# A graph attention layer, twice: the work behind each layer with nodes on partitions instead of channels

## The chip, the cores and the metric

The kernel runs on one core of a Trainium2 chip. The metric is the device time of one execution in microseconds (us). TensorE, VectorE (DVE in the profile), ScalarE (ACT), GpSimd (POOL) and SyncE (SP) run side by side, each through its own list of instructions, and wait for one another by semaphores only. SP here only starts DMA transfers.

## The reference, cut to what matters

There are 12,500 nodes with 96 channels and 400,000 edges, sorted by target. `h = relu(layernorm(x))` goes through two graph attention layers with a normalisation over all nodes behind each, and both x and h are added at the end:

```
def gat(x, W, a_src, a_dst, b):            # src, dst: the edges and a loop at every node
    h = x @ W.T
    e = leaky((h @ a_src)[src] + (h @ a_dst)[dst], 0.2)
    ex = exp(e - segment_max(e, dst)[dst])
    alpha = ex / segment_sum(ex, dst)[dst]
    return segment_sum(h[src] * alpha[:, None], dst) + b
def graph_norm(x, weight, bias, mean_scale):
    xc = x - mean_scale * mean(x, axis=0)
    return weight * xc * rsqrt(mean(xc * xc, axis=0) + 1e-5) + bias
hin = relu(layernorm(x))
h = leaky(graph_norm(gat(hin, W1, ...)), 0.01)
h = graph_norm(gat(h, W2, ...))
out = x + leaky(h + hin, 0.01)
```

## The kernel before, in words

The nodes go in 25 windows of 500 (`NW`, `WIN`). A window lies in one of two ways: with nodes on partitions it is 125 partitions of 4 nodes with 96 channels each (`BLOCK`, `BPW`, `C`); with channels on partitions it is 96 partitions of 500 nodes. The kernel has these stages.

- First table. x is loaded with nodes on partitions in five pieces of five windows (L465) and normalised by VectorE and ScalarE (L1846 to L1867). For every window TensorE turns the four blocks (L1329), ScalarE copies the result, channels on partitions, into a ring `Y` (L1026), TensorE projects it back to nodes on partitions with the weights and the two attention vectors (L1090), ScalarE copies that (L801), and SP stores `Y` into a DRAM buffer `y_d[0]` (L497) and the projection into the DRAM `table`, 99 numbers a node (L500).
- Edges of layer 1 (`fast(0)`). GpSimd gathers the table's rows by source, 128 an instruction (L749); the other engines weigh them and sum them into `acc`, which holds 98 sums for each node: 96 channels, the sum of the weights, and one row from which the weight of the node's own loop comes. Channels lie on partitions.
- Behind layer 1 (`finish(0)`). The two rows of weights go by DMA to 125 partitions (L661), are worked out there in a few VectorE operations, split in three bf16 parts and brought back by DMA as rows (L678). Then, window by window with channels on partitions: TensorE spreads the two rows over 96 partitions (L1314, L1318) and projects the window of `y_d` that SP loads (L670, L1317); VectorE multiplies twice and adds (L1806, L1808, L1800); ScalarE adds the bias with a sum (L965) and squares with a sum (L984). A chain of one-column operations gives scale and offset of each channel (L1823 to L1838).
- Second table. ScalarE applies scale and offset (L1004), VectorE the activation into `Y`, and clears `acc` (L1929, L1932), TensorE projects (L1090), ScalarE copies (L801), SP stores `Y` to `y_d[1]` and the projection to the table.
- Edges of layer 2 (`fast(1)`), as before, and the same work behind it (`finish(1)`).
- Last pass. SP loads the first input again from `y_d[0]` and x again, window by window (L705, L711); ScalarE applies scale and offset (L1004), VectorE adds and activates (L1944, L1946), TensorE turns the window to nodes on partitions (L1359), VectorE adds x (L1955), ScalarE starts the store (L1056).

The order of each engine's instructions is written out by hand; windows go round rings of four buffers, and a semaphore count for every step says which window has passed it. `link` puts a VectorE operation behind a wait for the one before it. An engine's instructions wait in their order, so what stands behind a waiting instruction waits too. In SP's list the loads behind a layer (`load_inputs`) come behind the edges and ahead of the stores of the next table. The functions that the change touches:

Of the kernel before, what the change touches and what calls it, by code (L numbers as in the profile page):

```python
# [5 lines left out]
P = 128  # L6
C = 96
BLOCK = 125
BPW = 4
# [94 lines left out]
def gat_kernel(nc, x, src, dst, W1, as1, ad1, b1, W2, as2, ad2, b2, gn_w, gn_b, gn_ms, out):  # L104
# [25 lines left out]
    with ExitStack() as ctx:  # L130
# [11 lines left out]
        y_d = [dram(f"y_d{l}", [C, N]) for l in range(2)]  # L142
# [10 lines left out]
        z_rows = big[:, 0:N].bitcast(BF16).rearrange("p (z n) -> p z n", z=2)  # L153
# [10 lines left out]
        gn = sb("gn", [P, 5])  # L164
        stat = sb("stat", [P, 12])

        z_col = sb("z_col", [P, 2, N // BLOCK])
        z_rest = sb("z_rest", [P, 2, N // BLOCK])
        z_parts = sb("z_parts", [P, PARTS, 2, N // BLOCK], BF16)
        win_sum = sb("win_sum", [P, 2, NW])  # L170
# [44 lines left out]
        def parts(base, *widths):  # L215

            at, found = 0, []
            for width in widths:
# [11 lines left out]
        _, res, xout = parts(room, RING * WIN, RING * WIN, RING * BXW)  # L230
        res = res.rearrange("p (b n) -> p b n", b=RING)
        xout = xout.rearrange("p (b k c) -> p b k c", b=RING, k=BPW)

        squares = room[:, RING * WIN:RING * WIN + 2 * X_LOAD * BXW]
        junk = room[:, RING * WIN:(RING + 2) * WIN].rearrange("p (b n) -> p b n", b=2)

        side = sb("side", [P, RING * WIN])
        lin = side[:, :].rearrange("p (b n) -> p b n", b=RING)
# [32 lines left out]
        none = none.bitcast(BF16).rearrange("p (b k d) -> p b k d", b=2, k=2)  # L271
        counts = arena.bitcast(U8).rearrange("p (d k) -> p k d", k=KN)
# [7 lines left out]
        bank_tab = [psTab, psH]  # L280
        bank_z = [psD, psZ]
# [20 lines left out]
        z_moved self_weight z_split z_back z_spread z_copied h_spread both_made norm_ready biased square_ready gn_var gn_std gn_ready  # L302
        lin_ready v_ready v_back out_ready
# [11 lines left out]
                "x_in table_written y_written y_in awin_in gathered".split()}  # L315
# [10 lines left out]
        g = [dict(zip(edge_names.split(), either[l])) for l in range(2)]  # L326
# [9 lines left out]
        left = [{k: dict(after_one[l]).get(v, 0) for k, v in g[l].items()} for l in range(2)]  # L336
        for l in range(2):
            g[l].update(zip(by_pool, either[0][-len(by_pool):]))
            left[l].update({k: 16 * TILES * l for k in by_pool})
# [111 lines left out]

        x_loads = [(w, min(X_LOAD, NW - w)) for w in range(0, NW, X_LOAD)]
# [5 lines left out]
        def _(sp):  # L458
# [12 lines left out]
            for to, of in ((wraw[0:C, 0, :], W1), (wraw[0:C, 1, :], W2),  # L471
                           (avec[0:C, 0:1], column(as1)), (avec[0:C, 1:2], column(ad1)),
                           (avec[0:C, 2:3], column(as2)), (avec[0:C, 3:4], column(ad2)),
                           (gn[0:C, 0:1], column(b1)), (gn[0:C, 1:2], column(b2)),
                           (gn[0:C, 2:3], column(gn_w)), (gn[0:C, 3:4], column(gn_b)), (gn[0:C, 4:5], column(gn_ms))):
                sp.dma_start(to, of).then_inc(s["weights_in"], 16)
# [14 lines left out]
            def store_windows(l):  # L491

                def turn(i, r):
                    w = i * RING + r
                    sp.wait_ge(s["y_ready"], l * NW + w + 1)
                    passed()
                    sp.dma_start(y_d[l][:, cols(w)], Y[0:C, r, :]).then_inc(ring["y_written"][r], 16)  # L497
# [156 lines left out]
            def load_inputs(l):  # L654


                all_landed(sp, "y_written", NW, l + 1)
                sp.wait_ge(s["edges_done"], l + 1)

                for row in range(2):  # L660
                    sp.dma_start(z_col[0:BLOCK, row, :], acc[C + row:C + row + 1, 0:N]).then_inc(s["z_moved"], 16)  # L661

                def load(i, r):
                    if not exists(NW, i, r):
                        return
                    w = i * RING + r

                    since(sp, "h_spread", l * NW + w + 1 - RING)
                    passed()
                    sp.dma_start(Y[0:C, r, :], y_d[l][:, cols(w)]).then_inc(ring["y_in"][r], 16)  # L670

                for r in range(RING):
                    load(0, r)

                sp.wait_ge(s["z_split"], l + 1)
                for k in range(PARTS):
                    for z in range(2):
                        sp.dma_start(z_rows[k:k + 1, z, :], z_parts[0:BLOCK, k, z, :]).then_inc(s["z_back"], 16)  # L678
                over(sp, NW, lambda i, r: load(*step(i, r, RING)))
# [19 lines left out]
            sp.wait_ge(s["gn_ready"], 2)  # L699

            def load_last(i, r):
                w = i * RING + r
                since(sp, "v_ready", w + 1 - RING)
                passed()
                sp.dma_start(res[0:C, r, :], y_d[0][:, cols(w)]).then_inc(ring["y_in"][r], 16)  # L705
                pi, pr = step(i, r, -RING)
                if exists(NW, pi, pr):

                    sp.wait_ge(ring["table_written"][pr], 16 * rounds_of(NW, 2, pi, pr))
                    passed()  # L710
                sp.dma_start(xout[0:BLOCK, r, :, :], of_window(x, w)).then_inc(ring["x_in"][r], 16)  # L711

            over(sp, NW, load_last)


        @block.gpsimd
        def _(pool):
# [63 lines left out]
            edges_one(pool, unordered, fast, general)  # L781
            pool.wait_ge(s["flag_two_ready"], 1)
# [1200 lines left out]
```

## Time and profile before

| | us |
|---|---|
| time, median of 3 runs | 6653.78 (6651.81 to 6653.84) |
| profiled execution: its own time | 6648.93 |
| profiled execution: span, first to last instruction | 6646.9 |
| GpSimd busy | 4627.6 (70%) |
| TensorE matmuls busy | 4354.6 (66%) |
| VectorE busy | 4169.7 (63%) |
| ScalarE busy | 3537.3 (53%) |
| behind layer 1, then the second table | 99.4, then 58.3 |
| behind layer 2, then the last pass | 98.8, then 94.2 |

The span is what the trace covers; the execution's own time is 2 us longer, and the timed runs lie a little above it. Busy times are averages over stages with different limits: the two edge stages make up nearly all of them, and a stage's own limit is read from the busy times within it. The last two lines are the stretches from the first transfer of `finish` to the first use of scale and offset, and from there to the end of the stage. In a row of the timeline the columns are the start in us, the length in us, engine, line, operation, output and inputs with their shapes, and in brackets how long the engine had been idle and what ended that; "x4" is a row of four instructions in one. PEld is TensorE's loading of weights, SPq the issue of a DMA.

### The profile page before, as it was taken

How to read it: one execution, taken by the hardware profiler on the slowest of the kernel's cores; microseconds unless marked ns; L12 is line 12 of the kernel's file. 1: busy time of each engine (PE TensorE's matmuls, PEld its weight loads, DVE VectorE, ACT ScalarE, POOL GpSimd, SP SyncE). 2: the span in 40 equal slices, each digit the busy share in tenths (PEclk: the TensorE clock that was granted, in tenths of full speed). 3: DMA queues.
4: the chain of work that ended last, by engine and by line, in shares of the span. 5: the costliest groups of instructions: out<-in, count | busy, mean ns of one | idle time of the engine just before them, and what ended most of it. 6: DMA issues, size and time to landing. Idle time of an engine off the chain costs nothing.

```text
span 6646.9 us, 115169 instructions
## 1 busy us (share of the span) xinstructions
PE 4354.6 (66%) x26107; PEld 3273.5 (49%) x26107; DVE 4169.7 (63%) x11055; ACT 3537.3 (53%) x9267; POOL 4627.6 (70%) x4894
## 2 busy tenths in 40 slices
PE   4677766667677677766677556656656666656665
PEld 4455555555555555554453444444444444445442
DVE  5777777777777777764565345655655655655635
ACT  2455555555555555555565355655655656656644
POOL 2777777777777777777770577777777777777750
PEclk7655556555555555555575555755755755755755
DMA  4222222222222222232222322222222222222213
GB/s 127 61 61 58 58 59 59 58 59 60 58 59 60 58 58 60 58 58 62 54 62 51 74 62 54 63 63 54 63 63 54 63 63 54 62 64 54 62 39 109
DMA packets 356584, 411.51 MB, mean 62 GB/s; under 512 B 198054, under 2 KB 265929, under 8 KB 355054
## 3 DMA queue, kind: packets, MB, share of 16 engines
q0 software_dynamic: 156000, 247.42, 18.8%
q1 hardware_dynamic: 196836, 154.04, 8.4%
q10 hardware_dynamic: 3250, 4.80, 0.2%
q8 instruction: 144, 2.36, 0.1%
q14 instruction: 354, 2.90, 0.1%
HBM read 334.92 MB, written 72.03 MB: 61 GB/s over the span
## 4 chain that ended last, share of the span: by engine, by line
POOL 68%; issue 23%; PE 4%; DMA 3%; DVE 1%; SPq 1%; POOLq 0%; ACT 0%; DVEq 0%; ACTq 0%
POOL big L749 68%; PE bank L1317 1%; PE bank L1090 1%; DMA out_dram<-room 1%; DMA y_d<-room 1%; DMA room<-y_d 0%; PE bank L1318 0%; PE bank L1155 0%; DMA big<-in_x_dram 0%; PE bank L1314 0%; DMA head_a<-table 0%; SPq L465 0%; PE bank L1329 0%; PE bank L1213 0%; PE bank L1120 0%
## 5 line engine op out<-in xcount | busy, mean ns | idle before, releaser
L749 POOL DMA_INDIRECT big<-table,c_idx x4875 | 4612.1, 946 | 1798.8 <-issue 1484.8
L838 ACT ACTIVATE side<-bank 64x512 bf16<-64x512 f32 (+1 forms) x1365 | 737.1, 540 | 1703.6 <-PE bank L1120 1570.6
L1155 PE MATMUL bank<-room,big 128*98 128x64 f32 x9750 | 1572.3, 335 | 1.0
L1155 PEld LDWEIGHTS bank<-room,big 128*98 128x98 f32 x9750 | 1473.9, 248 | 16.7
L826 ACT ACTIVATE big<-big,c_w 128x97 f32<-128x97 f32 x4875 | 1393.3, 365 | 0.1
L1120 PE MATMUL bank<-ident,room 128*64 128x128 f32 x4875 | 1193.1, 388 | 142.0 <-ACT side L838 77.6
L1512 DVE TENSOR_TENSOR arena<-bank,arena 125x500 f32 x979 | 663.3, 677 | 374.8 <-DVE arena L1512 85.9
L1120 PEld LDWEIGHTS bank<-ident,room 128*64 128x64 f32 x4875 | 688.9, 157 | 333.1 <-issue 186.8
L1181 PE MATMUL bank<-arena 128*125 128x250 bf16 x1958 | 554.9, 401 | 446.9 <-DVE arena L1512 305.3
L1240 PE MATMUL bank<-ident,c_v 128*25 128x128 f32 x195 | 79.9, 410 | 1025.5 <-DVE c_v L1637 1025.5
L1635 DVE TENSOR_REDUCE c_own<-bank 128x50 f32<-128x150 f32 x195 | 61.0, 313 | 921.8 <-DMA big<-table,c_idx 893.3
L1240 PEld LDWEIGHTS bank<-ident,c_v 128*25 128x25 f32 x195 | 22.9, 117 | 1070.4 <-DVE c_v L1637 1021.5
L1181 PEld LDWEIGHTS bank<-arena 128*125 128x125 bf16 x1958 | 296.9, 197 | 495.0 <-issue 484.4
L817 ACT ACTIVATE c_dl<-bank 128x50 f32<-128x50 f32 x195 | 41.4, 212 | 909.2 <-PE bank L1108 909.2
L1139 PEld LDWEIGHTS bank<-a_parts,side 64*128 64x128 bf16 x4875 | 223.6, 100 | 454.6 <-issue 444.5
L1567 DVE SCALAR_TENSOR_TENSOR pt<-bank,arena 125x512 f32<-125x512 f32 x300 | 329.3, 1098 | 168.2 <-ACT bank L887 166.0
L1213 PE MATMUL bank<-pt,big 125*97 125x256 f32 x1200 | 410.5, 475 | 31.1 <-DVE pt L1567 26.2
L1521 DVE SCALAR_TENSOR_TENSOR bank<-big,node_a,bank 125x256 f32<-125x256 bf16 x588 | 259.0, 485 | 203.3 <-ACT big L875 196.8
L1139 PE MATMUL bank<-a_parts,side 64*128 64x6 bf16 x4875 | 338.1, 168 | 49.2 <-ACT side L838 39.2
L1422 DVE TENSOR_TENSOR room<-bank,c_dl 128x1600 f32<-128x1600 f32 x195 | 354.1, 1816 | 2.9 <-DVE side L1584 0.5
L875 ACT ACTIVATE big<-arena,head_big 125x512 bf16<-125x512 uint8 x300 | 350.8, 1222 | 0.0
L866 ACT ACTIVATE arena<-arena 125x4000 uint8<-125x4000 uint8 x89 | 313.5, 3523 | 0.0
(255 smaller groups left out, 5335.9 us busy)
## 6 DMA issues: line engine op xcount, KB each, us to landing
big<-table,c_idx POOLq DMA_INDIRECT x4875
counts_d<-arena SPq DMA_DIRECT2D x89, 488.3 KB
big<-table SPq DMA_DIRECT2D x150, 193.4 KB
arena<-counts_d SPq DMA_DIRECT2D x6, 3125.0 KB
a_win<-table SPq DMA_DIRECT2D x975, 0.5 KB
room<-y_d SPq DMA_DIRECT2D x75, 187.5 KB, 2.5
table<-room SPq DMA_DIRECT2D x50, 193.4 KB
y_d<-room SPq DMA_DIRECT2D x50, 187.5 KB, 5.8
```

The lines of the kernel that those rows point to most:

```text
L749: pool.indirect_dma_start(rows[:, r, t, :], None, table, bass.IndirectOffsetOnAxis(ap=c_idx[:, r, t:t + 1], axis=0)).then_inc(ring["gather ...
L826: last = act.activation(rows[:, r, t, 0:C + 1], rows[:, r, t, 0:C + 1], ACT.Copy, scale=c_w[:, PAIR[r], t:t + 1])
L838: act.activation(onehot_t[0:W, k % TURN_BUFS, 0:n * P], psX[0:W, 0:n * P], ACT.Copy).then_inc(s["onehot_copied"], 1)
L875: act.activation(none[0:BLOCK, h, :, :], counts[0:BLOCK, 2 * n:2 * n + 2, :], ACT.Relu, scale=-BIG, bias=head_big[0:BLOCK, :]).then_inc(s[ ...
L1120: last = pe.transpose(psX[0:W, (t % TURNED) * P:(t % TURNED + 1) * P], onehot[:, r, t, :], ident[:, :])
L1139: last = pe.matmul(psT[:, at:at + PARTS * 2], onehot_t[0:W, k % TURN_BUFS, (t % TURNED) * P:(t % TURNED + 1) * P], a_parts[0:W, r, t // GT ...
L1155: last = pe.matmul(bank_sum[PAIR[r]][0:SUMS, k * W:(k + 1) * W], rows[:, r, t, 0:SUMS], onehot[:, r, t, :], start=(t % GT == 0), stop=(t % ...
L1181: last = pe.matmul(bank_build[(BT * r + t) % 2][0:BLOCK, n * CODE:(n + 1) * CODE], oh_lo[:, h, t % HALF, n * BLOCK:(n + 1) * BLOCK], oh_co ...
L1213: last = pe.matmul(head_out[0:C + 1, :], head_h[0:BLOCK, j % HP, 2 * n % BPW + k, 0:C + 1], pt[0:BLOCK, n % 2, k, :], start=False, stop=(n ...
L1422: dve.tensor_tensor(onehot[:, r, :, :], iota_bank.unsqueeze(1).to_broadcast([P, CT, W]), c_dl[:, r, 0, :].unsqueeze(2).to_broadcast([P, CT ...
L1512: dve.tensor_tensor(place, new, place, ALU.add).then_inc(s["binned"], 1)
L1567: dve.scalar_tensor_tensor(out=pt[0:BLOCK, n % 2, :, :], in0=bank_exp, scalar=1.0, in1=counts[0:BLOCK, 2 * n:2 * n + 2, :], op0=ALU.min, o ...
```

## The change

Behind both layers the nodes stay on partitions. TensorE turns the four blocks of `acc` of a window (98 x 125 each) into PSUM. With nodes on partitions the weights are one number a partition, so nothing is spread and nothing goes through DMA; the node's own term is taken from the table (projected already) instead of from `y_d`, which is gone. The united windows are kept in `U`, in the big buffer of the gathered rows, minus a shift (the mean of the first window). GpSimd adds up the windows and their squares, TensorE sums these over partitions with a matrix of ones, and the statistics are worked out on 125 x 96. `U` has then to be turned for the second table, and need not be in the last pass, which writes its output with nodes on partitions. x is loaded during `finish(1)` instead of in the last pass, and GpSimd makes the last two additions of a window with the input. The loops are written out, not rolled. The vectors of the normalisation are loaded spread over 125 partitions. GpSimd clears `acc` between the layers.

```diff
 # SP, behind a layer (was: z_col, y_d and z_rows)
+                for w in range(NW):
+                    if w >= RING:
+                        sp.wait_ge(s["weighed"], l * NW + w + 1 - RING)
+                    sp.dma_start(h_in[0:BLOCK, w % RING, :, :], of_window(table, w)).then_inc(ring["h_landed"][w % RING], 16)
+                    k = w // RING
+                    if l == 1 and w % RING == RING - 1 and k < len(x_loads):
+                        first, n = x_loads[k]
+                        sp.dma_start(x_homes[k][0:BLOCK, 0:n * BXW].rearrange("p (w c) -> p w c", c=BXW),
+                                     x[first * WIN:(first + n) * WIN, :].rearrange("(w p b) c -> p w (b c)", p=BLOCK, b=BPW)).then_inc(x_loaded[k], 16)
 # SP, last pass: only the stores of the output
+                sp.wait_ge(s["out_ready"], w + 1)
+                sp.dma_start(of_window(out, w), x_of(w)).then_inc(home, 16)
 # SP, tables: no store of Y any more
-                    sp.dma_start(y_d[l][:, cols(w)], Y[0:C, r, :]).then_inc(ring["y_written"][r], 16)
 # GpSimd, behind a layer
+            def finish(l):
+                pool.wait_ge(s["edges_done"], l + 1)
+                made.link(pool.memset(sums_w[0:BLOCK, :, :, :], 0.0))
+                for w in range(NW):
+                    pool.wait_ge(s["shifted"], l * NW + w + 1)
+                    made.start(pool.tensor_tensor(sums_w[0:BLOCK, 0, :, :], sums_w[0:BLOCK, 0, :, :], u_of(w), ALU.add))
+                    pool.wait_ge(s["squared"], l * NW + w + 1)
+                    if w > 0:
+                        pool.wait_ge(s["added_up"], l * NW + w)
+                    pool.tensor_tensor(sums_w[0:BLOCK, 1, :, :], sums_w[0:BLOCK, 1, :, :], squares_u[0:BLOCK, w % 2, :, :], ALU.add).then_inc(s["added_up"], 1)
+                    made.settle()
 # GpSimd, behind finish(0)
+            pool.memset(acc[:, :], 0.0).then_inc(s["acc_clear"], 1)
 # GpSimd, last pass (add_x is called two windows behind)
+            def add_x(w):
+                pool.wait_ge(s["v_active"], w + 1)
+                pool.tensor_tensor(x_of(w), x_of(w), u_of(w), ALU.add).then_inc(s["out_ready"], 1)
+            for w in range(NW):
+                pool.wait_ge(s["hres_made"], w + 1)
+                pool.tensor_tensor(turned_w[0:BLOCK, w % 4, :, :], turned_w[0:BLOCK, w % 4, :, :], wide(gn_off), ALU.add).then_inc(s["hro_made"], 1)
 # ScalarE, behind a layer; self_weights(w + 2), weigh(w), square(w - 1) for each window
+                def self_weights(w):
+                    act.wait_ge(s["sums_turned"], l * NW + w + 1)
+                    act.activation(z_col[0:BLOCK, 1, w * BPW:(w + 1) * BPW], of_back(w)[:, :, C + 1], ACT.Exp, scale=-1.0).then_inc(s["self_weight"], 1)
+                def weigh(w):
+                    act.wait_ge(s["z_made"], l * NW + w + 1)
+                    act.wait_ge(ring["h_landed"][w % RING], nth("h_landed", l, w))
+                    for b in range(BPW):
+                        k = w * BPW + b
+                        last = act.activation(weighed_h[0:BLOCK, w % 2, b, :], h_in[0:BLOCK, w % RING, b, 0:C], ACT.Copy, scale=z_col[0:BLOCK, 1, k:k + 1])
+                    last.then_inc(s["weighed"], 1)
+                def square(w):
+                    act.wait_ge(s["shifted"], l * NW + w + 1)
+                    act.activation(squares_u[0:BLOCK, w % 2, :, :], u_of(w), ACT.Square).then_inc(s["squared"], 1)
 # ScalarE, last pass
+                for b in range(BPW):
+                    k = w * BPW + b
+                    last = act.activation(turned_w[0:BLOCK, w % 4, b, :], x_of(w)[:, b, :], ACT.Relu, bias=xs[0:BLOCK, 1, k:k + 1], scale=xs[0:BLOCK, 0, k:k + 1])
+                last.then_inc(s["hres_made"], 1)
 # TensorE, behind a layer
+                def turn_sums(w):
+                    if w >= RING:
+                        pe.wait_ge(s["u_made"], l * NW + w + 1 - RING)
+                    for b in range(BPW):
+                        last = pe.transpose(of_back(w)[:, b, :], acc[0:SUMS, w * WIN + b:(w + 1) * WIN:BPW], ident[0:SUMS, 0:SUMS])
+                    last.then_inc(s["sums_turned"], 1)
+                ... (four windows, then four matmuls of ones with U's first window, the other windows)
+                pe.wait_ge(s["added_up"], (l + 1) * NW)
+                for z, bank in enumerate((psE, psU)):
+                    for b in range(BPW):
+                        last = pe.matmul(bank[0:BLOCK, 0:C], ones[0:BLOCK, 0:BLOCK], sums_w[0:BLOCK, z, b, :], start=(b == 0), stop=(b == BPW - 1))
 # TensorE, second table: as the first one, with U turned
+                    normal = xn[0:BLOCK, r, b, :] if l == 0 else U[:, w * BPW + b, :]
 # VectorE, behind a layer; unite(w), weights(w + 1), the shift once, the subtraction for each window
+                def weights(w):
+                    dve.wait_ge(s["self_weight"], l * NW + w + 1)
+                    link(dve.tensor_tensor(z, of_back(w)[:, :, C], weight, ALU.add))
+                    link(dve.reciprocal(z, z))
+                    dve.tensor_tensor(weight, weight, z, ALU.mult).then_inc(s["z_made"], 1)
+                def unite(w):
+                    dve.wait_ge(s["weighed"], l * NW + w + 1)
+                    for b in range(BPW):
+                        last = dve.scalar_tensor_tensor(out=U[:, k, :], in0=of_back(w)[:, b, 0:C], scalar=z_col[0:BLOCK, 0, k:k + 1],
+                                                        in1=weighed_h[0:BLOCK, w % 2, b, :], op0=ALU.mult, op1=ALU.add)
+                    dve.tensor_tensor(u_of(w), u_of(w), wide(shift), ALU.subtract).then_inc(s["shifted"], 1)
+                dve.tensor_scalar(tmp_s, tmp_s, EPS, None, ALU.add).then_inc(s["gn_var"], 1)
 # VectorE, second table
+            link(dve.memset(Y[C:C + 1, :, :], 1.0))
+            for w in range(NW):
+                link(dve.tensor_tensor(u_of(w), u_of(w), wide(gn_scale), ALU.mult))
+                link(dve.tensor_tensor(u_of(w), u_of(w), wide(gn_off), ALU.add))
+                dve.scalar_tensor_tensor(out=u_of(w), in0=u_of(w), scalar=SLOPE_ACT, in1=u_of(w), op0=ALU.mult, op1=ALU.max).then_inc(s["xn_ready"], 1)
 # VectorE, last pass (scale_u multiplies u by gn_scale, one window ahead)
+                dve.wait_ge(s["hro_made"], w + 1)
+                dve.tensor_tensor(u_of(w), u_of(w), turned_w[0:BLOCK, w % 4, :, :], ALU.add).then_inc(s["v_made"], 1)
+                scale_u(w + 1)
+                dve.wait_ge(s["v_made"], w + 1)
+                dve.scalar_tensor_tensor(out=u_of(w), in0=u_of(w), scalar=SLOPE_ACT, in1=u_of(w), op0=ALU.mult, op1=ALU.max).then_inc(s["v_active"], 1)
+                own.settle()
```

## Rows read from the trace of the kernel before

**Rows 1.** The page's chain that ended last, shares of the span by engine.
```profile
POOL 68%; issue 23%; PE 4%; DMA 3%; DVE 1%; SPq 1%; POOLq 0%; ACT 0%; DVEq 0%; ACTq 0%
```

**Rows 2.** Busy time by stage: stretch, length, engines, granted clock, DMA share, GB/s.
```profile
57.00:117.00 60.00, 59.05 (x282) 58.04 (x280) 20.91 (x43) 22.44 (x47) 0.00 (x0) 0.79 0.51 162
3537.30:3636.70 99.40, 72.87 (x100) 15.75 (x100) 52.74 (x97) 54.45 (x130) 0.00 (x0) 0.50 0.20 51
3636.70:3695.00 58.30, 51.77 (x200) 47.18 (x200) 24.98 (x51) 29.94 (x50) 0.00 (x0) 0.50 0.53 156
6453.90:6552.70 98.80, 72.87 (x100) 15.71 (x100) 52.74 (x97) 53.89 (x129) 0.00 (x0) 0.50 0.20 51
6552.70:6646.90 94.20, 30.73 (x100) 24.75 (x100) 45.57 (x75) 19.74 (x25) 0.00 (x0) 0.50 0.46 153
```

**Rows 3.** Two stretches of the same view, and an x load in the chain.
```profile
30.00:32.00 2.00, 0.00 (x0) 0.00 (x0) 2.00 (x2) 0.00 (x0) 0.00 (x0) 1.00 0.34 119
3543.00:3544.00 1.00, 0.00 (x0) 0.00 (x0) 0.26 (x1) 0.29 (x1) 0.00 (x0) 0.50 0.87 276
...
11.41 8.17 SPq L465
```

**Rows 4.** Timeline: operations like the new ones, on TensorE, VectorE and ScalarE.
```profile
6559.79 1.23 PE L1359 MATMUL bank<-ident,room 96*125 96x96 f32 x4 [1.75 <-DVE room L1946]
3692.34 2.15 PE L1090 MATMUL bank<-wext,room 97*125 97x99 f32 x8 [0.21 <-DVE room L1929]
97.46 0.85 PEld L1329 LDWEIGHTS bank<-ident,room 125*96 125x96 f32 x4
100.06 0.85 PEld L1329 LDWEIGHTS bank<-ident,room 125*96 125x96 f32 x4
3515.67 0.85 DVE L1560 SCALAR_TENSOR_TENSOR side<-bank,node_a,side 125x256 f32<-125x256 f32 x2
54.73 2.61 DVE L1867 SCALAR_TENSOR_TENSOR room<-big,xs 125x384 f32<-125x384 f32 x5
3544.00 0.78 DVE L1815 RECIPROCAL z_col<-z_rest 125x100 f32<-125x100 f32 x1
3544.81 0.26 DVE L1816 TENSOR_TENSOR z_col<-z_col 125x100 f32<-125x100 f32 x1
3537.31 1.73 DVE L1811 MEMSET room<- 1x2000 f32 x1 [1.74 <-issue]
3517.28 1.43 ACT L826 ACTIVATE big<-big,c_w 128x97 f32<-128x97 f32 x5
6552.72 2.89 ACT L1004 ACTIVATE side<-acc,stat 96x500 f32<-96x500 f32 x4 [0.80 <-DVE stat L1838]
```

**Rows 5.** Groups of GpSimd by line: busy us, mean ns, idle before.
```profile
L749 POOL DMA_INDIRECT big<-table,c_idx x4875 | 4612.1, 946 | 1798.8 <-issue 1484.8 <-ACT c_idx L819 313.9
...
L732 POOL CAST big<-arena 128x250 f32<-128x250 int32 x1 | 0.4, 392 | 0.1
L733 POOL CAST iota<-arena 128x64 f32<-128x64 int32 x1 | 0.2, 236 | 0.1
```

**Rows 6.** Timeline: GpSimd and VectorE beside each other, at the start.
```profile
6.63 10.57 POOL L737 MEMSET acc<- 128x12564 f32 x1 [0.15 <-POOL room L735]
13.40 3.84 DVE L1854 TENSOR_SCALAR xs<-xs 125x20 f32<-125x20 f32 x1
21.52 0.17 DVE L1854 TENSOR_SCALAR xs<-xs 125x20 f32<-125x20 f32 x1
...
161.40 1.23 DVE L1445 SCALAR_TENSOR_TENSOR arena<-arena 125x1024 f32<-125x1024 f32 x1
161.78 1.65 POOL L749 DMA_INDIRECT big<-table,c_idx  x1 [0.31 <-issue]
168.23 1.22 DVE L1452 TENSOR_TENSOR arena<-arena 125x1024 f32<-125x1024 f32 x1
168.74 1.53 POOL L749 DMA_INDIRECT big<-table,c_idx  x1 [0.30 <-issue]
```

More of the change, by code:

```diff
@@ L987, in finish @@
-                act.wait_ge(s["z_moved"], 32 * (l + 1))
-                act.activation(z_col[0:BLOCK, 1, :], z_col[0:BLOCK, 1, :], ACT.Exp, scale=-1.0).then_inc(s["self_weight"], 1)
-                for r in range(3):
-                    copy_weights(0, r)
-                bias(0, 0)
-                act.wait_ge(s["biased"], l * NW + 1)
-                own.link(act.activation(stat[0:C, 8:9], win_sum[0:C, 0, 0:1], ACT.Copy, scale=-1.0 / WIN))
-                over(act, NW, turn)
-                act.wait_ge(s["gn_var"], l + 1)
@@ L1007, in _ @@
+                square(NW - 1)
+                act.wait_ge(s["gn_var"], l + 1)
+                act.activation(shift, tmp_s, ACT.Sqrt).then_inc(s["gn_std"], 1)
             for k, (w, n) in enumerate(x_loads):
@@ new lines, in finish @@
+                pe.wait_ge(s["edges_done"], l + 1)
+                for w in range(RING):
+                    turn_sums(w)
+                pe.wait_ge(s["u_made"], l * NW + 1)
+                for b in range(BPW):
+                    last = pe.matmul(psTab[0:BLOCK, 0:C], ones[0:BLOCK, 0:BLOCK], U[:, b, :], start=(b == 0), stop=(b == BPW - 1))
+                last.then_inc(s["shift_sum"], 1)
+                for w in range(RING, NW):
+                    turn_sums(w)
+                pe.wait_ge(s["added_up"], (l + 1) * NW)
@@ L1336, in _, with make_table @@
+            def make_table(l):
+                if l == 0:
+                    over(pe, NW, lambda i, r: first_turn(0, i, r))
+                else:
+                    for w in range(NW):
+                        first_turn(1, w // RING, w % RING)
+                project(l, (NW - 1) // RING, (NW - 1) % RING)
+            make_table(0)
             pe.wait_ge(s["tab_copied"], NW)
@@ L1833, in finish @@
[L1833 to L1838 removed]
+                    z, weight = [z_col[0:BLOCK, k, w * BPW:(w + 1) * BPW] for k in range(2)]
@@ new lines, in find_shift @@
+                def find_shift():
+                    dve.wait_ge(s["shift_sum"], l + 1)
+                    link(dve.tensor_scalar(shift, psTab[0:BLOCK, 0:C], 1.0 / WIN, None, ALU.mult))
+                    own.start(dve.tensor_tensor(about, shift, gn[0:BLOCK, l, :], ALU.add))
+                weights(0)
+                for w in range(NW):
+                    unite(w)
+                    weights(w + 1)
+                    if w == 0:
+                        find_shift()
+                    dve.wait_ge(s["u_made"], l * NW + w + 1)
+                    dve.tensor_tensor(u_of(w), u_of(w), wide(shift), ALU.subtract).then_inc(s["shifted"], 1)
```

312 lines of the change are left out of this document (109 added, 203 removed).

## The prediction

> **What bounds the kernel now.** I read the chain of waits first, then the busy time by stage, then the transfers of the stages that the change touches. 68% of the chain is GpSimd issuing row gathers and 23% the gaps between them [rows 1]: the two edge stages. The change touches neither, so all it can move lies in five stretches [rows 2]: making the first table (57 to 117 us), the work behind layer 1 (99.4 us), the second table (58.3 us), and behind layer 2 the same work (98.8 us) and the last pass (94.2 us). The reader should see a different limit in each. Behind a layer TensorE is busy for 72.87 of 99.4 us, in a row: 25 windows of 2.91 us; the rest is the round trip of the weights through DMA ahead of the loop and the statistics behind it. The second table and the last pass run at 156 and 153 GB/s with half of the DMA engines' time used.
>
> That half is a whole. The load of x runs at 119 GB/s with a share of 0.34, while loads of 96 rows of y_d reach 276 GB/s at 0.87 [rows 3]. 0.34 of 16 engines is 5.4: a transfer over 125 partitions uses about five engines, and these are full; one over 96 rows uses them all. A window of 125 rows (193 KB) therefore takes 1.65 us on those five, and one piece of x (937.5 KB) 8.2 us, as the row of L465 says. In the last pass two such transfers and y_d make 3.6 us a window, all that the stage shows (94.2 us).
>
> **Behind layer 1, new.** The round trip of the weights, and TensorE's 2.91 us a window, go. TensorE now turns four blocks a window, 1.23 us (L1359) [rows 4], and is idle most of the time. What is late next is a ring between VectorE and ScalarE: `weights(w+1)` stands behind `unite(w)` in VectorE's order, `weigh(w+1)` waits for it, and `unite(w+1)` waits for that. Its links, from [rows 4]:
> - unite, four SCALAR_TENSOR_TENSOR of 96: two of 256 take 0.85 (L1560), so 0.42 each, less 160 elements at about 1 ns: 0.27; four 1.06 us.
> - weights, three linked operations of 4 elements: L1816 takes 0.26 for 100 elements, so 0.16, and starts 0.03 behind the one it is linked to: 0.19 each, 0.57 us.
> - weigh, four activations of 96: five take 1.43 (L826), four 1.16 us.
> - two hand-overs: 0.1 us.
>
> That is 2.89, less what neighbours overlap: 2.8 us. GpSimd's two additions a window run beside it. No row shows an addition there. The nearest are casts, with one input: 392 ns for 250 elements, 236 for 64 [rows 5], so 0.8 ns an element and 0.5 us for 384. That is the low end for an addition. If the second input is read in turn, the slope doubles: 0.82 us, 0.9 with the link to the next; with three passes 1.13, the high end. I take 0.9, the doubled row. The Trainium skill's page "GPSIMD Engine Reference" (Performance versus the Vector engine) has an addition of 2048 fp32 at 4497 ns, which scales to an estimate of 0.84 us, and no row here shows one; the sum by it would be some 3 us lower.
>
> GpSimd and VectorE also hold each other off. The first TENSOR_SCALAR of L1854 took 3.84 us, to 17.24, and the memset of GpSimd that began at 6.63 ended at 17.20; the same instruction takes 0.17 when GpSimd is idle [rows 6]. The other way round, a gather issue that starts at 161.78, 0.85 us ahead of the end of a VectorE operation with two SBUF inputs (L1445), takes 1.65, and one at 168.74, 0.71 ahead of L1452's end, 1.53; the mean is 0.95 [rows 5]. Each is longer by what was left, less about 0.14. So an operation with two inputs in SBUF keeps GpSimd from reading. Whether an addition of GpSimd keeps such a VectorE operation waiting, no row shows; I take it that the hold goes both ways, as it does for L1854. In this loop the subtraction of the shift (384 elements, 0.56 us by L1867) and the third small operation of `weights` have two SBUF inputs; the addition of the squares ends at about the time when the latter starts, and I add 0.1: 2.9 us a window, what it was.
>
> Ahead of the loop ScalarE needs three windows turned before it weighs the first (its `self_weights(2)` comes first): 0.1 + 3 x 1.25 + 0.2 + 1.2 = 5.3 us; unite 1.06, four fp32 matmuls for the shift 2.15 (L1090, eight records), shift and subtraction 1.1: the second unite starts at 9.6. 23 more windows: 76.3. Behind: unite 1.06, subtraction 0.56, square 0.55 (between L826 and L1004), addition 0.9, eight matmuls 4.3 (twice L1090's), the statistics on 125 x 96 instead of 96 x 1, eleven operations at 0.29 (L1816) with a reciprocal of 0.78 (L1815) and a root 0.3, 4.4; links 0.4. Together 88.5.
>
> In layer 1 GpSimd then clears acc: 10.57 us [rows 6], from 79.7 to 90.3. VectorE's `tmp_s + EPS` is a TENSOR_SCALAR in SBUF, the instruction that waited in L1854; due at 86.2, it waits to 90.3. That is 4.1 more: 92.6 instead of 99.4, **-6.8**.
>
> By the Trainium skill's page "SBUF — State Buffer" (Who interferes with whom), an operation with two SBUF inputs contends with a GpSimd instruction that reads SBUF, and not with one that only writes. The trace agrees [rows 6], and the page adds the direction that it lacks; by it, only the TENSOR_SCALAR waits for the memset, as taken here.
>
> **The second table.** VectorE first fills a row of ones, 1.73 (L1811), hidden before in the wait for the weights, on the path now; then three linked operations, 1.75. TensorE turns each window again, which the old order had no need of: four turns and eight projection records every 2.60 us in the first table (97.46 to 100.06) [rows 4], always busy. It is the bound: first window at 5.3, 24 x 2.6, the last projection and its neighbours 2.9: 70.6 instead of 58.3, **+12.3**. The transfers, 1.65 us a window without y_d, fit beneath. The clock granted behind layers is 0.50, 1.2 GHz; the whole first table at a mean of 0.79 took 60 us for some 25 windows, 2.4 each: the lower bound is 5 us less.
>
> **The first table.** TensorE is busy for 59 of 60 us; without y_d's stores only its 1.3 us of stalls go: **-1.3**. The wider loads of the norm's vectors, five of 48 KB, delay weights_in by some 2 us, hidden behind x's statistics.
>
> **Behind layer 2.** SP now puts the five pieces of x into the queue that brings the table's windows, one behind each fourth window. All are 125 rows: 21 windows and five pieces, 21 x 1.65 + 5 x 8.2 = 75.7, with issue and first latency 2.3, and window 20 is there at 78 us. The arithmetic alone would weigh it at 8.4 + 19 x 2.9 = 63.5. From 78.4 on: four windows 11.6, weigh 1.2, the tail 12.2: 103.4 instead of 98.8, **+4.6**. The bounds: nothing hidden in the queue, as here; everything, if the pieces of x ran beside the windows on other engines, 88.5, which is -10.3.
>
> **The last pass.** y_d and x are no longer loaded; only the output remains, 1.65 us a window. ScalarE's four activations with scale and bias take 1.5 (L1004: 0.70 apart at 500 elements, 0.36 at 96). VectorE has three operations of 384, all with two SBUF inputs, 0.53 each (L1867, five in 2.61): 1.6. GpSimd has two additions, 1.8. With the hold they run one after another: 3.4 a window, 85 us, 2 for the first, 4.1 for the last store as before: 91.1 instead of 94.2, **-3.1**.
>
> Sum: -1.3 - 6.8 + 12.3 + 4.6 - 3.1 = +5.7 us. The profiled execution took 6648.93 (span 6646.9) and would take 6654.6; the median shown, 6653.78, becomes **6659 us**. What a measurement of this kernel can tell from no change is about 0.2%, 13.3 us: this is no change.
>
> **Ends of the unknown costs.** Additions at 0.5 us: the last pass 2.6 a window, -20 there, -3 elsewhere: 6637. At 1.13: the last pass 3.86, +11.5; the squares' addition now ends 0.3 after `weights` wants the port, 23 windows +6 behind layer 1, +1.5 behind layer 2: 6679. Both with the hold.
>
> **Rivals.**
> - The hold doesn't work against VectorE, and GpSimd slips in beside it. The last pass falls to GpSimd's 1.8 a window: 45 + 2 + 4.1 = 51, 43 less than before where the forecast has 3; behind the layers 3 less than forecast: 6659 - 40 - 3 = 6616, faster. For it: no row shows GpSimd's reads holding VectorE. Against: the exact remainders [rows 6], which show a hold on whole instructions.
> - GpSimd's additions are dearer than the doubled cast. It decides from about 1.0 us on, where the last pass no longer gains and the squares stretch the ring behind both layers; at 1.13 it is 6679, at 1.3 (last pass 4.2 a window, ring 3.3) 6692, slower. For it: nothing but casts and memsets has been seen there, and two waits lie between its instructions. Against: a cast's slope is small.
> - The pieces of x do not hold up the windows behind layer 2 (-14.9) and TensorE gets the higher clock in the second table (-5): 6639, just faster. Against: the constant 119 GB/s at 0.34.
>
> **How the numbers follow.** Forecast 0.48, hold absent 0.16, dear additions 0.22, transfers and clock kinder 0.14. The forecast's own range is 6642 to 6679. Around it some 0.08 lies above 6667 and 0.05 below 6640; so faster 0.26, same 0.44, slower 0.30. The range reaches from the first rival's 6616, a little under it, to the second's 6690.
>
> **What would show it.** GpSimd's additions start to start near 0.9; in the last pass VectorE's operations longer than 0.56 or late by an addition, about 3.4 us a window; TensorE's turns and projections 2.6 apart in the second table; VectorE's `+ EPS` ending with the memset of acc; windows behind layer 2 waiting for the table's loads from about the eighth on. It is wrong if the last pass is much under 3 us a window, or the ring behind layer 1 far from 2.9.

## The result, and the profile after

The changed kernel takes 6637.19 us (median of 14 runs, 6635.20 to 6639.19) against 6653.17 us before (14 runs, 6647.81 to 6656.96): ratio 0.9978, 95% interval 0.9970 to 0.9986. By the medians that is 16 us or 0.24% faster, just past what this measurement tells from no change; forecast were 6659 us and no change. The time lies inside the whole range that was given (6616 to 6690), but below the forecast's own 6642, and on the other side of before.

The page's chain that ended last, shares by engine; [rows 1] is its counterpart. The edge stages still bound the whole.

```profile
POOL 68%; issue 23%; PE 3%; DVE 2%; DMA 2%; SPq 1%; ACT 1%; POOLq 0%; DVEq 0%; ACTq 0%
```

The five stages of [rows 2], with the same columns (stretch, length, then PE, PEld, DVE, ACT, POOL, clock, DMA share, GB/s):

```profile
57.00:117.00 60.00, 60.00 (x282) 59.60 (x281) 21.43 (x43) 22.88 (x47) 0.00 (x0) 0.64 0.29 98
3536.00:3624.70 88.70, 35.21 (x124) 29.62 (x124) 56.40 (x214) 44.20 (x153) 60.86 (x52) 0.50 0.19 56
3624.70:3694.70 70.00, 64.80 (x300) 63.75 (x300) 41.51 (x78) 24.49 (x50) 0.00 (x0) 0.55 0.22 66
6450.50:6551.90 101.40, 35.23 (x124) 29.61 (x124) 51.88 (x214) 43.15 (x152) 50.32 (x51) 0.50 0.27 97
6551.90:6635.30 83.40, 0.00 (x0) 0.00 (x0) 73.56 (x75) 37.98 (x100) 61.77 (x50) 0.50 0.19 58
```

Behind the layers and in the last pass TensorE has nearly left (35 of 88.7 us, then none at all), VectorE and GpSimd have come in. The second table is TensorE's: 64.8 of 70 us. From the ends of operations in the two timelines the account is, in us:

| stage | before | after | change | forecast |
|---|---|---|---|---|
| start and first table, to its last copy | 120.7 | 120.2 | -0.5 | -1.3 |
| edges of layer 1 | 3416.6 | 3415.8 | -0.8 | 0 |
| behind layer 1 | 99.4 | 88.75 | -10.65 | -6.8 |
| second table, to its last copy | 58.3 | 69.9 | +11.6 | +12.3 |
| from there to the first gather | 12.9 | 10.5 | -2.4 | 0 |
| edges of layer 2 | 2746.0 | 2745.4 | -0.7 | 0 |
| behind layer 2 | 98.8 | 101.4 | +2.6 | +4.6 |
| last pass | 94.2 | 83.4 | -10.8 | -3.1 |
| sum (of the profiled executions) | 6646.9 | 6635.3 | -11.6 | +5.7 |

The forecast missed by 17.3 us, and 7.7 of them are the last pass, 3.9 the work behind layer 1.

### The profile page after: what moved, and what is told of

The parts are those of the page before. It is cut to its first block, busy times and chain, and to the rows that moved or that the text cites. A ratio compares the mean times of both kernels' runs of the same rounds, so it can differ in the third digit from the quotient of the medians.

```text
span 6635.3 us, 114691 instructions
## 1 busy us (share of the span) xinstructions
PE 4283.9 (65%) x26155; PEld 3311.1 (50%) x26155; DVE 4218.1 (64%) x11316; ACT 3529.9 (53%) x9388; POOL 4799.0 (72%) x5047
## 4 chain that ended last, share of the span: by engine, by line
POOL 68%; issue 23%; PE 3%; DVE 2%; DMA 2%; SPq 1%; ACT 1%; POOLq 0%; DVEq 0%; ACTq 0%
POOL big L738 68%; PE bank L1087 1%; DMA arena<-table 1%; PE bank L1336 1%; DVE big L1951 0%; ACT arena L996 0%; DVE big L1812 0%; PE bank L1152 0%; DMA big<-in_x_dram 0%; SPq L476 0%; DMA head_a<-table 0%; SPq L669 0%; DVE big L1948 0%; PE bank L1210 0%; PE bank L1326 0%
```

## Experiments

All start from the changed kernel, but for the last. The diffs show only the lines that matter, without semaphore increments. The stages that an edit doesn't touch are the ruler: in the profiles of the seven single edits behind layer 1, second table, behind layer 2 and last pass repeat within 0.5 us wherever they are not edited.

**One input from PSUM in the last pass.** VectorE's scale row and its scaled window go to PSUM.

```diff
-own.start(dve.tensor_tensor(u_of(w), u_of(w), wide(gn_scale), ALU.mult))
+own.start(dve.tensor_tensor(scaled[w % 2], u_of(w), wide(scale_row), ALU.mult))
-dve.tensor_tensor(u_of(w), u_of(w), turned_w[0:BLOCK, w % 4, :, :], ALU.add)
+dve.tensor_tensor(u_of(w), scaled[w % 2], turned_w[0:BLOCK, w % 4, :, :], ALU.add)
```

> The changed kernel, but in the last pass the scale row and the scaled window lie in PSUM, so that two of VectorE's three operations have one input in SBUF instead of two; one copy of the row is added ahead. Theory, hold: GpSimd and VectorE exclude each other while an addition of GpSimd and a VectorE operation with two inputs in SBUF read, and 3.00 us a window is 2 x 0.99 and 3 x 0.34. Then two of the three run beside the additions: 2.3 us a window, the last pass 66 us instead of 83.4, about 6620 us. Rival, hand-overs: the chain addition, sum, leaky, addition sets the period by its semaphores; the chain is the same, 3.0 us a window and 6637 us.

Measured: 6621.88 us, ratio to before 0.9949 (0.9933 to 0.9966); last pass 64.3 us. First the timeline of the changed kernel in that pass (start, us, engine, line; L798 and L802 are GpSimd's two additions), a window's worth:

```profile
6557.89 1.24 POOL L798 TENSOR_TENSOR room<-room,big 125x384 f32<-125x384 f32 x1 [0.49 <-DVE big L1951]
6558.21 1.34 DVE L1942 TENSOR_TENSOR big<-big,arena 125x384 f32<-125x384 f32 x1
6559.10 1.31 POOL L802 TENSOR_TENSOR arena<-arena 125x384 f32<-125x384 f32 x1
6559.48 1.35 DVE L1951 SCALAR_TENSOR_TENSOR big<-big 125x384 f32<-125x384 f32 x1
6560.74 0.55 DVE L1948 TENSOR_TENSOR big<-big,arena 125x384 f32<-125x384 f32 x1
6560.90 1.24 POOL L798 TENSOR_TENSOR room<-room,big 125x384 f32<-125x384 f32 x1 [0.49 <-DVE big L1951]
```

Then the same stretch of the experiment:

```profile
6568.15 0.99 POOL L802 TENSOR_TENSOR arena<-arena 125x384 f32<-125x384 f32 x1
6568.18 1.37 DVE L1958 SCALAR_TENSOR_TENSOR big<-big 125x384 f32<-125x384 f32 x1
6569.10 1.31 POOL L798 TENSOR_TENSOR room<-room,big 125x384 f32<-125x384 f32 x1
6569.48 0.55 DVE L1955 TENSOR_TENSOR big<-bank,arena 125x384 f32<-125x384 f32 x1
6569.95 0.55 DVE L1949 TENSOR_TENSOR bank<-big,bank 125x384 f32<-125x384 f32 x1
6570.37 0.99 POOL L802 TENSOR_TENSOR arena<-arena 125x384 f32<-125x384 f32 x1
```

The same multiplication that takes 1.34 us beside an addition of GpSimd takes 0.55 beside one when it writes and reads PSUM; the one that kept two inputs in SBUF (L1958) is still held to 1.37. So an addition of GpSimd does hold VectorE, which no row of before showed, and the hand-overs are not the period. It now is 2.22 us a window, and both engines are busy without a gap (33.0 of 33 us from 6565 to 6598): GpSimd's two additions, 0.95 apart and one of them 0.32 late behind L1958, make 2.22, VectorE's three operations with their one hold 2.21. Which of the two sets the period is not shown.

**The last addition on VectorE.** VectorE makes the last addition of the input, one window behind, in place of GpSimd.

```diff
-pool.tensor_tensor(x_of(w), x_of(w), u_of(w), ALU.add).then_inc(s["out_ready"], 1)
+dve.tensor_tensor(x_of(w), x_of(w), u_of(w), ALU.add).then_inc(s["out_ready"], 1)
```

> The changed kernel, but the last addition of the input is done by VectorE, one window behind, instead of GpSimd. Theory, hold: one addition of GpSimd (0.99) and four VectorE operations at 0.34 exclude each other, 2.35 us a window, and VectorE's four at 0.56 are 2.25 by themselves: 2.35 to 2.5, the last pass 67 to 71 us, about 6623 us. Rival: the division of work is what counts, GpSimd relieves VectorE, and VectorE with its operations as long as they are in the changed kernel (0.55, 1.34, 1.34) and one more becomes the bound at 3.8 us a window: 103 us, about 6657 us.

Measured: 6631.65 us, ratio 0.9965 (0.9952 to 0.9977); last pass 73.5 us, two windows in 5.34, so 2.67 each.

```profile
6583.44 0.55 DVE L1946 SCALAR_TENSOR_TENSOR big<-big 125x384 f32<-125x384 f32 x1
6583.90 0.55 DVE L1941 TENSOR_TENSOR big<-big,arena 125x384 f32<-125x384 f32 x1
6584.29 1.01 POOL L795 TENSOR_TENSOR arena<-arena 125x384 f32<-125x384 f32 x1 [2.13 <-ACT arena L1050]
6584.37 1.34 DVE L1935 TENSOR_TENSOR room<-room,big 125x384 f32<-125x384 f32 x1
6585.64 0.55 DVE L1931 TENSOR_TENSOR big<-big,arena 125x384 f32<-125x384 f32 x1
```

Both expectations missed the size: the hold was under-priced at 2.35 to 2.5, the rival's 3.8 is far off. The rows give the price list that fits all three kernels: VectorE's operations follow each other at 0.47 us, and the one that meets an addition of GpSimd is followed at 1.27, 0.80 later. So 3 x 0.47 + 2 x 0.80 = 3.01 (measured 3.00), 4 x 0.47 + 0.80 = 2.68 (measured 2.67), and with one hold 3 x 0.47 + 0.80 = 2.21 (measured 2.22). The addition that GpSimd was given costs VectorE 0.80 where doing it would cost 0.47: by this one part the change loses 10 us of last pass (83.4 against 73.5). Of these, 8.3 are the 25 windows, and 1.6 lie behind the last addition: from its end to the end of the span are 6.5 us in the changed kernel and 4.9 here.

**EPS by an operation with two inputs.**

```diff
-dve.tensor_scalar(tmp_s, tmp_s, EPS, None, ALU.add)
+dve.scalar_tensor_tensor(out=tmp_s, in0=tmp_s, scalar=EPS, in1=ones[0:BLOCK, 0:C], op0=ALU.add, op1=ALU.mult)
```

> The changed kernel, but EPS is added by an operation with two inputs in SBUF (the sum times a tile of ones) instead of a TENSOR_SCALAR. Theory, kind of instruction: GpSimd's clearing of acc (3612.13 to 3622.7) holds only the TENSOR_SCALAR and the memset, not an operation with two inputs. The addition ends at 3618.3 instead of 3622.8, the statistics are done 4.5 us sooner, and then the memset of the row of ones is the next that waits, due at 3620.7, until 3622.7: the second table starts 2.5 us sooner, about 6634.7 us (4.5 and 6632.7 if that memset is not held). Rival, any instruction of VectorE is held while GpSimd clears: it ends at 3622.8 as before, 6637 us.

Measured: 6636.12 us, ratio 0.9974 (0.9963 to 0.9984), too small a step for the time alone; behind layer 1 84.31 us instead of 88.75, which is 4.4. GpSimd's clearing, the addition and the memset, of the changed kernel, the pattern of [rows 6]:

```profile
3612.13 10.57 POOL L786 MEMSET acc<- 128x12564 f32 x1
3618.01 4.75 DVE L1839 TENSOR_SCALAR arena<-arena 125x96 f32<-125x96 f32 x1
3625.21 1.73 DVE L1927 MEMSET room<- 1x2000 f32 x1 [0.48 <-DVE arena L1844]
```

and of the experiment:

```profile
3615.73 10.57 POOL L786 MEMSET acc<- 128x12564 f32 x1
3621.61 0.26 DVE L1839 SCALAR_TENSOR_TENSOR arena<-arena,ones 125x96 f32<-125x96 f32 x1
3624.32 1.73 DVE L1927 MEMSET room<- 1x2000 f32 x1 [0.48 <-DVE arena L1844]
```

The hold goes by the kind of instruction: TENSOR_SCALAR waits to the clearing's end, the operation with two inputs takes its 0.26. It goes by where the input lies as well. In the changed kernel another TENSOR_SCALAR, which reads PSUM, takes 0.26 inside the same clearing:

```profile
3615.96 0.26 DVE L1832 TENSOR_SCALAR arena<-bank 125x96 f32<-125x96 f32 x1 [5.86 <-PE bank L1326]
```

VectorE's memset, expected to be held as well, was not: it ran its 1.73 us inside the clearing, which ended at 3626.30.

**Weights before unite.**

```diff
-unite(w)
 weights(w + 1)
+unite(w)
```

> The changed kernel, but behind the layers VectorE makes the weights of window w+1 ahead of uniting window w instead of behind it. Theory, ring: 2.71 us a window are the four links unite, weights, weigh and the hand-overs; with weights ahead the ring is open, and GpSimd is next with 2 x 0.99 and the 0.34 and 0.1 of the two operations that exclude it: 2.4 us a window, 24 x 0.3 = 7 us less behind layer 1, 1 to 3 less behind layer 2, where the loads hold the windows up: about 6628 us. Rival, GpSimd with its holds sets the 2.71 already: no change in either, 6637 us.

Measured: 6638.42 us, ratio 0.9976 (0.9966 to 0.9986); behind layer 1 87.3 us, 2.65 us a window. The theory's number missed: the ring opened, and a hold took its place. The third small operation of `weights` has two inputs in SBUF and now falls into GpSimd's addition:

```profile
3582.51 0.18 DVE L1804 RECIPROCAL z_col<-z_col 125x4 f32<-125x4 f32 x1
3582.55 0.99 POOL L773 TENSOR_TENSOR arena<-arena,big 125x384 f32<-125x384 f32 x1 [0.70 <-DVE big L1829]
3582.73 0.84 DVE L1805 TENSOR_TENSOR z_col<-z_col 125x4 f32<-125x4 f32 x1
```

In the changed kernel L1805 takes 0.16 and starts 0.14 before the addition's row ends (3604.13, the row ends at 3604.27).

**The ring without hold.** The same order, and the sum of weights, its reciprocal and the shift in PSUM.

```diff
-z, weight = [z_col[0:BLOCK, k, w * BPW:(w + 1) * BPW] for k in range(2)]
+z, weight = of_back(w)[:, :, C], z_col[0:BLOCK, 1, w * BPW:(w + 1) * BPW]
-dve.tensor_tensor(u_of(w), u_of(w), wide(shift), ALU.subtract)
+dve.tensor_tensor(u_of(w), u_of(w), wide(psTab[0:BLOCK, 0:C]), ALU.subtract)
```

> The changed kernel with the weights ahead of uniting, and the sum of weights, its reciprocal and the shift kept in PSUM, so that no operation of VectorE in the loop behind the layers has two inputs in SBUF. Theory, ring and hold: with the weights ahead alone the third small operation met GpSimd's addition and took 0.84 instead of 0.16, which gave the opened ring's gain back (2.65 instead of 2.71 us a window). Without two SBUF inputs nothing is held: VectorE's own 2.0 to 2.1, ScalarE's 1.85 and GpSimd's 1.9 us a window remain, so 2.1: 24 x 0.6 = 14 us less behind layer 1, 74 to 75 us; behind layer 2 the loads bind, 98 to 101 us: about 6621 us. Rival, the ring had another link (TensorE's turns, ScalarE's order): 2.6 to 2.7 us a window, 6636 us.

Measured: 6622.14 us, ratio 0.9950 (0.9933 to 0.9966); behind layer 1 72.2 us, 2.01 us a window; behind layer 2 98.3. Two following windows, L1805 now inside the addition and still 0.16:

```profile
3576.71 1.00 POOL L773 TENSOR_TENSOR arena<-arena,big 125x384 f32<-125x384 f32 x1
3576.91 0.16 DVE L1805 TENSOR_TENSOR z_col<-z_col,bank 125x4 f32<-125x4 f32 x1
3578.72 0.99 POOL L773 TENSOR_TENSOR arena<-arena,big 125x384 f32<-125x384 f32 x1
```

That behind layer 2 a loop faster by 0.7 us a window gave only 3.1 us says that something else binds there.

**The pieces of x behind the windows.**

```diff
-if l == 1 and w % RING == RING - 1 and k < len(x_loads):    # inside the loop over windows
+if l == 1:                                                  # behind it
+    for k, (first, n) in enumerate(x_loads):
```

> The changed kernel, but the five pieces of x are asked for behind the last of the table's windows behind layer 2, not one behind each fourth window. Theory, queue: behind layer 2 the 101.4 us are windows waiting behind pieces of x; without them the stage is that behind layer 1 (88.75) less the 4.55 us in which the clearing of acc holds VectorE there: 84.2 us, 17 less. The pieces land 8.1 apart while the last pass takes five windows of 3.0 us from each, so it stays at 83.4: about 6620 us. Rival, the pieces use other engines than the windows and the waits have another cause: 101 us as before, and the last pass begins with a wait for x, 6637 us or more.

Measured: 6624.50 us, ratio 0.9954 (0.9938 to 0.9971); behind layer 2 84.24 us (84.2 expected), last pass 83.42 as before the edit.

**112 and 13 rows.**

```diff
+HALVES = ((0, 112), (112, BLOCK))
-sp.dma_start(h_in[0:BLOCK, w % RING, :, :], of_window(table, w))
+for lo, hi in HALVES:
+    sp.dma_start(h_in[lo:hi, w % RING, :, :], of_window(table, w)[lo:hi])
```

> The changed kernel, but each load of x (at the start and behind layer 2) and each load of a table window behind the layers is two transfers, of 112 and of 13 rows, instead of one of 125. Theory, five engines: 125 rows go over five of the sixteen DMA engines, 112 over all and 13 over 13, so a piece of x takes 2.5 to 3.5 us instead of 8.1. At the start VectorE's 6.6 us a piece becomes the limit, and the work behind layer 1 begins 9 to 11 us sooner; behind layer 2 no window waits any more, 84.2 us instead of 101.4: about 6611 us. Rival, the memory or the queue sets the 119 GB/s, not the engines: pieces as long as before, the doubled issues cost 0.3 us each in SP's order, 6637 to 6645 us.

Measured: 6617.48 us, ratio 0.9945 (0.9928 to 0.9962); behind layer 2 83.4 us. In the chain of waits of the changed kernel five loads of windows stand there (start, us, what), one behind each piece of x:

```profile
6459.77 10.45 DMA arena<-table
6474.77 9.79 DMA arena<-table
6489.22 9.66 DMA arena<-table
6503.18 10.78 DMA arena<-table
6518.16 10.37 DMA arena<-table
```

In the chains of both experiments none of these five is left. The load of x at the start shows why the second works, in the columns of the first view; in the changed kernel, then with 112 and 13 rows:

```profile
2.00:8.00 6.00, 0.00 (x0) 0.00 (x0) 0.00 (x0) 0.07 (x1) 5.26 (x11) 1.00 0.31 107
```

```profile
2.00:8.00 6.00, 0.00 (x0) 0.00 (x0) 0.00 (x0) 0.07 (x1) 5.26 (x11) 1.00 1.04 225
```

A share of a third at 107 GB/s becomes all engines at 225: not the memory but the number of engines held the 125 rows back. That there are two transfers in place of one is hardly the reason: in the changed kernel the second piece of x was issued by 3.37 us and the first landed at 11.40, so two were under way at that third as well, and loads of 96 rows had 0.87 without being split [rows 3]. The expected 2.5 to 3.5 us a piece were too few (937.5 KB at 225 GB/s are 4.3), and of the 9 to 11 us at the start only 4.5 came (first table done at 115.7 instead of 120.2), as the first TENSOR_SCALAR, now due at 10.36, took 6.87 us, to the end of the clearing of acc.

By the Trainium skill's page "DMA: Bandwidth & Descriptors" (Why a DMA increments its semaphore by 16 and not by 1, on how many engines) a transfer takes the largest number of engines, up to 16, that divides its outermost dimension; by that it is 5 for 125 rows, 16 for 112, 13 for 13. The shares, 0.31 to 0.34 [rows 3] for 125 rows and 1.04 for the two, agree.

**All together.** These edits but for the last addition, which stays with GpSimd, in one kernel, with the stores of the output in 112 and 13 rows, the row of ones written ahead of the loop, and the first TENSOR_SCALAR replaced as EPS was.

> The changed kernel with everything that the earlier runs showed: the ring without hold, EPS by an operation with two inputs, the row of ones written ahead of the loop behind layer 1, the pieces of x behind the last window and in 112 and 13 rows, as the windows behind the layers and the stores of the output, the last pass with one input from PSUM, and at the start the scaling of the sums (held to 17.23 by the clearing of acc) by an operation with two inputs. Theory, holds and engines add up stage by stage: start -13 us (6.5 by the shorter loads as in the run with 112 and 13 rows, 6.7 by the hold), behind layer 1 67.7 us instead of 88.75, second table 68.2 instead of 69.9, behind layer 2 67.7 instead of 101.4, last pass 63.5 instead of 83.4: 89 us less, about 6548 us. Rival, with both loops at 2.0 us a window the transfers become the bound again, the windows behind layer 2 and then x in the last pass: 10 to 25 us of it are lost there, 6558 to 6573 us.

Measured: 6550.81 us, ratio 0.9846 (0.9833 to 0.9860), 86 us below the changed kernel.

```profile
3527.00:3594.20 67.20, 35.22 (x124) 29.61 (x124) 53.55 (x215) 47.27 (x153) 57.61 (x52) 0.50 0.28 75
3594.20:3662.30 68.10, 65.17 (x300) 64.04 (x300) 39.77 (x76) 24.49 (x50) 2.44 (x1) 0.53 0.22 68
6418.00:6484.70 66.70, 35.21 (x124) 29.61 (x124) 51.88 (x214) 46.04 (x152) 49.51 (x51) 0.50 0.57 137
6484.70:6549.10 64.40, 0.00 (x0) 0.00 (x0) 54.04 (x77) 37.63 (x100) 55.33 (x50) 0.50 0.29 85
```

67.2, 68.1, 66.7 and 64.4 us against 67.7, 68.2, 67.7 and 63.5 expected: the causes add up stage by stage, and the second table is what is left of the change's price. The first table is done at 109.0, 11.2 us sooner than in the changed kernel where 13 were expected. 6.7 of them come on top of the run with 112 and 13 rows, about what the first TENSOR_SCALAR lost there (6.87 less its own 0.17). The 10 to 25 us of the rival did not come.

**The kernel before, once more.**

> The kernel before, unchanged, once more: how far one profile of it stands for another. Theory: the stages that the change touches repeat within 0.3 us (behind layer 1 99.4, second table 58.3, from its last copy to the first gather 12.9, behind layer 2 98.8, last pass 94.2), and the two edge stages move by one to four us each, so that a difference of 0.7 us between edge stages says nothing. Rival: the 12.9 us ahead of the first gather move by two us or more as well, and the 2.4 us found there are no effect of the change.

Measured: 6654.88 us, span 6652.7. Behind layer 1 99.6, second table 59.4, then 11.9 to the first gather, behind layer 2 99.3, last pass 95.8; the work behind layer 1 begins at 3539.9 instead of 3537.3. So 0.3 us was too strict for the stages with many transfers, which move by 1 to 1.6. In the executions of the edits that touch nothing ahead of layer 1 that begin lies between 3538.5 and 3540.0, in the changed kernel's own profile at 3536.0: differences of a few us between edge stages are no effect, and the first table's -0.5 is none that can be told. From the last copy to the first gather the two executions of before have 12.9 and 11.9, the changed kernel and its seven edits 9.7 to 10.7: a gain of 1 to 3 us is there.

## Why the prediction missed

Two steps failed by their size, and the stages in which they stand make 11.6 of the 17.3 us: the last pass's 3.4 us a window, which measured 3.00, and the 2.9 us of the ring behind layer 1, which measured 2.71.

**First table (-1.3, measured -0.5).** The term was a stall of TensorE: two of its turns stood 3.94 us apart in before (66.89 and 70.83), where 2.60 is the rule. It is gone, but it had cost nothing: six other windows of that execution took only 2.23 to 2.27, and in the changed kernel two do. Why some windows are faster stays open. The second execution of before has no such stall, and from the first turn to the last copy all three take 65.3 us. The 0.5 is an earlier start.

**Behind layer 1 (-6.8, measured -10.65).** The mechanism held: a ring of VectorE and ScalarE. The step that failed is the size of its period, 2.9. A window of the changed kernel:

```profile
3602.82 0.99 DVE L1812 SCALAR_TENSOR_TENSOR big<-bank,z_col,arena 125x96 f32<-125x96 f32 x4 [0.77 <-ACT arena L996]
3603.73 0.15 DVE L1803 TENSOR_TENSOR z_col<-bank,z_col 125x4 f32<-125x4 f32 x1
3604.33 1.17 ACT L996 ACTIVATE arena<-arena,z_col 125x96 f32<-125x96 f32 x4 [1.12 <-DVE z_col L1805]
3605.53 0.99 DVE L1812 SCALAR_TENSOR_TENSOR big<-bank,z_col,arena 125x96 f32<-125x96 f32 x4 [0.77 <-ACT arena L996]
```

From unite to weights 0.91, to weigh 0.60, to the next unite 1.20: 2.71 us. Of the 0.19 us too many, 0.1 had been added for a hold that the order just avoids; the rest is uniting, 0.99 where 1.06 was taken, and a hand-over that is cheaper than 0.1. From the second unite (9.2 us after the start, 9.6 forecast) to the last are 63.05 us instead of 66.7; the end behind it, 16.5, was forecast as 16.3, the hold of `+ EPS` in it as 4.1 and measured as 4.75 less its own 0.26.

**Second table (+12.3, measured +11.6).** TensorE turns and projects every 2.60 us, as read from the first table [rows 4]:

```profile
3643.45 1.04 PE L1336 MATMUL bank<-ident,big 125*96 125x125 f32 x4
3646.05 1.04 PE L1336 MATMUL bank<-ident,big 125*96 125x125 f32 x4
```

The mean granted clock was 0.55 and the pace the same: the clock rival's 5 us did not come. A higher clock by itself would not have brought them. In the first table of the run with x behind the windows the turns follow at 2.60 both at a granted clock of 1.00, 2.4 GHz (turns at 82.05 and 84.65), and of 0.50, 1.2 GHz (110.28 and 112.88). The 2.4 us a window of the prediction's lower bound came from counting 25 windows in a stretch that holds 282 products [rows 2], at 12 a window 23.5, so 2.55.

**Behind layer 2 (+4.6, measured +2.6).** The last window that waits for its load is weighed 77.4 us after the start, forecast was 78.4, and the two experiments on the pieces of x show the queue and the five engines. The 2.0 us are this 1.0, the shorter period of the last four windows, 0.8, and 0.2 of the end.

**Last pass (-3.1, measured -10.8).** This step turned the sign of the sum. That GpSimd and VectorE exclude each other is shown; the sum of whole durations, 3 x 0.53 + 2 x 0.9 = 3.4 us a window, is the term that was mis-sized: an operation of VectorE costs its 0.47 from start to start and an addition 0.80 of the 0.99 us that its row shows, together 3.00. That is 10 us; 2.3 came back, as the pass without its windows takes 8.4 (83.4 less 75) where 6.1 were forecast. They lie behind the last addition, 6.5 us from its end to the end of the span where 4.1 were taken; the kernel with all edits, whose stores are split, has 6.5 too, and the cause stays open. By the Trainium skill's page "SBUF — State Buffer" (SBUF: two separate sides), cited in the prediction by another section, whichever of two such instructions starts first has the ports that they share for all of its length, and the other is blocked: the trace agrees on who is blocked, now also where an addition holds VectorE, and the measurement, 0.80 us of the 0.99, decides on the size. The prediction's estimate of 0.84 us by the Trainium skill's page "GPSIMD Engine Reference" (Performance versus the Vector engine) stands against 0.99 measured.

**The rivals.** Hold absent: fell with the first experiment, where the operations with an operand in PSUM are no longer held. Dear additions: the price was right, 0.99, where this rival was to decide from 1.0 on, and its consequence was not, as an addition's row is longer than what it withholds. Transfers and clock kinder: its 6639 us is the measured time almost to the number, and both of its mechanisms are refuted; the pieces of x did hold the windows up, and the clock gave nothing. A matching sum proves no cause.

**Slips in the working.** Two sums do not come out as written, and neither bears on the miss: two transfers of 125 rows and one of y_d make more than 3.6 us on five engines (the two alone 3.3, y_d some 0.6, an estimate from [rows 3]), and the parts given for the statistics add up to 4.3, not 4.4.

**Beside the stages.** The 1 to 3 us ahead of the first gather were not forecast. Their cause is open: the y_d stores that left the queue there are a suspect, and no run put them back. That a transfer waits less there fits: the load of `t_int` in that chain takes 4.9 us in the second execution of before and 3.1 in the run with one input from PSUM. Between the -11.6 us of the two profiles and the -16 of the medians lies the choice of executions: the second profile of before is 5.8 us longer than the first, 2.6 of them ahead of the work behind layer 1.

## What to carry to other kernels

Price a shared resource from start to start of operations, not by the durations of rows: 0.06 us too many on each of three operations and 0.10 on each of two were the 0.4 us a window by which the last pass was missed. Work is not free on GpSimd: an addition there took 0.80 us from VectorE where VectorE needs 0.47 for it, unless VectorE's operations beside it keep an operand in PSUM. And the count of rows of a transfer decides how many DMA engines carry it, so 125 rows are better asked for as 112 and 13.

## What was not expected of the hardware

- A memset of VectorE (1 x 2000, 1.73 us) runs beside a memset of GpSimd at full pace, where a TENSOR_SCALAR in SBUF of 125 x 96 waits up to 4.5 us and one of 125 x 20 6.7 us; one that reads PSUM does not wait (0.26).
- GpSimd loses 0.32 us to an operation of VectorE that by itself shows 0.55; VectorE loses 0.80 to an addition that shows 0.99. Even an operation on four elements a partition waits for the addition to end (0.84 instead of 0.16).
- Two transfers of 112 and 13 rows moved 225 GB/s where one of 125 moved 107 in the same stretch.
